# Row maxima of an attention as three more contraction rows, a longer score lead, and a pair loop written out

### What is the reference?

```python
xw = windows(layernorm_c(x))           # 7 x 7 windows of 8 x 8 pixels, 64 channels
q, k, v = split(xw @ qkv_w + qkv_b)
logits = mean(q) * SCALE @ mean(k).T   # window against window
r_idx = top_k(logits, 4)               # 4 windows of keys for each window of queries
attn = softmax(qh * SCALE @ kh)        # 8 heads of 8, 64 queries x 256 keys
out = attn @ vh + depthwise_conv3x3(v)
x = x + (out @ wo_w + wo_b)
t = x + mixer(layernorm_t(x))          # FFT filters of 16 images, one of 4 branches
```

### Which lines change?

`each`, its load and the second matmul of each pair go. Ksel and Qbd get three more partitions (96 to 98). Those of Ksel are set to -1 once; those of Qbd receive the three parts of the slot's maxima by one transfer, `lay_max`, which SP issues after the four transfers of Rb, so one matmul over 99 rows gives the shifted score. A slot's maxima have to be complete before its first transposed scores, so LEAD becomes 11 and split, transpose and copy happen once a slot, for the slot ahead, at w = 3 (POOL) and w = 4 (PE, DVE). Qbd's four buffers rotate evenly and are loaded three slots ahead. The hardware loop over duos 1 to 6 becomes eight copies of the body, with constants for register values.

```diff
-MCUT = 4
-LEAD = 6
+LEAD = 11
+TURN = 4
+Q_BUFS = 4
+SROWS = QROWS + MTR
...
         def bodies(...):
-            body(0, True, False)
-            with eng.Fori(1, duos - 1) as d:
-                body(Duo(d), False, False)
-            body(duos - 1, False, True)
+            for d in range(duos):
+                body(d, d == 0, d == duos - 1)
...
+            def lay_max(g):
+
+                hold(sp, "sp", mt_copied, g + 1)
+                sp.dma_start(Qbd[g % Q_BUFS][QROWS:SROWS, :, :, :, :].rearrange("t p w h x -> t (p w h x)"),
+                             MT[:, :, :].rearrange("r h x -> r (h x)")).then_inc(max_laid, 16)
...
                 if prev:
                     rsums_spread(g - 1, (u - 1) % 2)
+                ahead = g + Q_BUFS - 1
+                if g + 1 < duos * UNITS:
+                    lay_max(g + 1)
+                if ahead < duos * UNITS:
+                    hold(sp, "sp", q_stored, (ahead // UNITS + 1) * (6 * 16 * NWIN))
                     hold(sp, "sp", st_ready, g * NWIN)
-                    load_q(d, u + 2)
+                    load_q(ahead)
...
                 for w in range(NWIN):
-                    if w == 1:
-                        split_max(g, u, 1)
-                    if w == 5 and not (last and u == UNITS - 1):
-                        split_max(g + 1, (u + 1) % UNITS, 0)
+                    if w == TURN - 1 and not (last and u == UNITS - 1):
+                        split_max(g + 1)
...
+            for m in range(2):
+                nc.vector.memset(Ksel[m][QROWS:SROWS, :, :, :, :], -1.0).then_inc(signs_ready, 1)
...
+            def copy_max(g):
+                hold(dve, "dve", mt_ready, g + 1)
+                hold(dve, "dve", max_laid, g * 16)
...
-                    if w == 2:
-                        copy_max(g, 1)
+                    if w == TURN and not (last and u == UNITS - 1):
+                        copy_max(g + 1)
-                    if w == 6 and not (last and u == UNITS - 1):
-                        copy_max(g + 1, 0)
...
             def scores_t(g, u, w):
                 k = (u * NWIN + w) % 2
-                part = 0 if w < MCUT else 1
-                if w in (0, MCUT):
-                    hold(pe, "pe", mt_copied, g * 2 + part + 1)
+                if w == 0:
+                    hold(pe, "pe", max_laid, g * 16 + 16)
                 hold(pe, "pe", exp_done, g * NWIN + w - 1)
                 for c in range(2):
                     for p in range(HP):
-                        out = ps[:, ST0 + 2 * k + c, p * 128:p * 128 + 128]
-                        mm(out, Ksel[u % 2][:, w, p, 2 * c:2 * c + 2, :].rearrange("r k x -> r (k x)"), query(u, w, p),
-                           start=True, stop=False)
-                        last = mm(out, each[:, p * NWIN + w:p * NWIN + w + 1].broadcast_to([NMAX, 128]),
-                                  MT[part][:].rearrange("r h x -> r (h x)"), start=False, stop=True)
+                        last = mm(ps[:, ST0 + 2 * k + c, p * 128:p * 128 + 128],
+                                  Ksel[u % 2][0:SROWS, w, p, 2 * c:2 * c + 2, :].rearrange("r k x -> r (k x)"),
+                                  query(g, w, p, SROWS), start=True, stop=True)
                 last.then_inc(st_ready, 1)
...
-                    if w == 2:
-                        transpose_max(g, u, 1, held, (aw - 1) % NWIN if more else LAST)
-                    if w == 6 and not (last and u == UNITS - 1):
-                        transpose_max(g + 1, (u + 1) % UNITS, 0, held, (aw - 1) % NWIN if more else LAST)
+                    if w == TURN and not (last and u == UNITS - 1):
+                        transpose_max(g + 1, held, (aw - 1) % NWIN if more else LAST)
...
-                        if w == 2:
-                            hold(pe, "pe", mt_copied, g * 2 + 2)
-                        if w == 6:
-                            hold(pe, "pe", mt_copied, g * 2 + 3)
+                        if w == TURN:
+                            hold(pe, "pe", mt_copied, g + 2)
```

More of the change, by code:

```diff
@@ L67 @@
 CUTS = [(3, 0, 16), (3, 16, 16), (3, 32, 16), (3, 48, 16), (2, 0, 32), (2, 32, 32), (1, 0, 64), (0, 0, 64)]
[L71 to L91, removed]
 def at(n, size=1):
-    return bass.ds(value_of(n), size)
+    return slice(n, n + size)
 def attention(nc, x, qkv_w, qkv_b, lepe_w, wo_w, wo_b, mats, x2_dram, u_dram):
@@ L164, in attention @@
         idxrow = sb("idxrow", [1, 2, WINDOWS * TOPK], I32)
-        Qbd = [sb(f"Qbd{b}", [QROWS, HP, NWIN, 2, PX], BF16) for b in range(4)]
-        Ksel = [sb(f"Ksel{m}", [QROWS, NWIN, HP, TOPK, PX], BF16) for m in range(2)]
+        Qbd = [sb(f"Qbd{b}", [SROWS, HP, NWIN, 2, PX], BF16) for b in range(Q_BUFS)]
+        Ksel = [sb(f"Ksel{m}", [SROWS, NWIN, HP, TOPK, PX], BF16) for m in range(2)]
         Vsel = [sb(f"Vsel{m}", [128, NWIN, 2, HEADS, HD + 1]) for m in range(2)]
@@ L169, in attention @@
         Mr = sb("Mr", [128, HP, NWIN])
-        Mb = [sb(f"Mb{m}", [128, 3, HP, NWIN], BF16) for m in range(2)]
-        MT = [sb(f"MT{part}", [NMAX, 2, PX], BF16) for part in range(2)]
+        Mb = [sb(f"Mb{m}", [128, MTR, HP, NWIN], BF16) for m in range(2)]
+        MT = sb("MT", [NMAX, 2, PX], BF16)
         Pr = [sb(f"Pr{k}", [128, 2, HP, 2, PX]) for k in range(2)]
@@ L243, in attention @@
         xp_loaded = sem("xp_loaded")
-        q_loaded = [sem(f"q_loaded{b}") for b in range(4)]
+        q_loaded = [sem(f"q_loaded{b}") for b in range(Q_BUFS)]
         k_gathered = sem("k_gathered")
@@ L447, in _ @@
             hold(sp, "sp", cleared, 4)
-            for u in range(2):
-                load_q(0, u)
+            for u in range(Q_BUFS - 1):
+                load_q(u)
             sp.dma_start(vimg_dram[duos - 1, :, 0:PAD:PAD - 1, :], zero).then_inc(border_stored, 16)
@@ L641, in _ @@
                                          ACT.Copy)
-            nc.scalar.activation(identb[:, :], consts, ACT.Copy)
-            nc.scalar.activation(each[:, :], eachf, ACT.Copy).then_inc(w_ready, 1)
+            nc.scalar.activation(identb[:, :], consts, ACT.Copy).then_inc(w_ready, 1)
             regs = [act.alloc_register(f"act_win{k}") for k in range(TOPK)]
@@ L828, in _ @@
             nc.vector.memset(Vt[:], 1.0)
+            for m in range(2):
+                nc.vector.memset(Ksel[m][QROWS:SROWS, :, :, :, :], -1.0).then_inc(signs_ready, 1)
             nc.vector.memset(Rb[:, :], 1.0)
-            for m in range(2):
-                nc.vector.memset(Mb[m][:], 0.0)
             nc.vector.memset(ps[:, OB, :], 1.0).then_inc(bank_set, 1)
@@ L992, in _ @@
             for n in range(LEAD):
-                for half in halves(n):
-                    row_max(n, 0, n, half)
-            copy_max(0, 0)
+                for half in halves(n % NWIN):
+                    row_max(n, n // NWIN, n % NWIN, half)
+            copy_max(0)
             def slot(d, u, first, last):
@@ L1159, in variance2, with query, scores @@
                 mm(misc, ones64[:, :], Sq2[:, :], start=True, stop=True).then_inc(var2_ready, 1)
-            def query(u, w, p):
-                return Qbd[Q_BUF[u]][0:QROWS, p, w, :, :].rearrange("r h x -> r (h x)")
-            def scores(d, n, u, w, half):
+            def query(g, w, p, rows):
+                return Qbd[g % Q_BUFS][0:rows, p, w, :, :].rearrange("r h x -> r (h x)")
+            def scores(n, half):
+                g, w = n // NWIN, n % NWIN
                 if half == halves(w)[0]:
@@ L1237, in _ @@
             for n in range(LEAD):
-                for half in halves(n):
-                    scores(0, n, 0, n, half)
-            transpose_max(0, 0, 0, LEAD - 1, LEAD - 1)
+                for half in halves(n % NWIN):
+                    scores(n, half)
+            transpose_max(0, LEAD - 1, (LEAD - 1) % NWIN)
             def slot(d, u, first, last):
@@ L1285, in slot @@
                     if more:
-                        scores(ad, n, au, aw, halves(aw)[0])
+                        scores(n, halves(aw)[0])
                     if w > 0:
@@ L2024, in const_mats @@
     mats[1] = np.eye(128, dtype=np.float32)
-    for part in range(3):
-        mats[2, HP * NWIN * part:HP * NWIN * (part + 1), 0:HP * NWIN] = -np.eye(HP * NWIN)
     return mats
```

94 lines of the change are left out of this document (39 added, 55 removed).

### What does the profiler show before the change?

The page is one execution under the profiler, slowest core; times in us unless marked ns, Lnnn a source line. Parts: engine busy times, 40 slices in busy tenths (PEclk is TensorE's granted clock), DMA queues, the critical chain, the costliest instruction groups (busy, mean ns, idle before and its releaser), DMA issues. The chain is left out here.

```text
span 3867.0 us, 165897 instructions
## 1 busy us (share of the span) xinstructions
PE 3143.3 (81%) x54334; PEld 2208.7 (57%) x54334; DVE 2284.3 (59%) x3852; ACT 2164.8 (56%) x4973; POOL 1314.7 (34%) x4160
## 2 busy tenths in 40 slices
PE   4517988988898898889889988988988278999955
PEld 1205665666565566656656665665665037777755
DVE  2246687678567767766776786677665253333322
ACT  1105777767676676767767776766786132333300
POOL 1004455445445444544454454445442000000000
PEclk9999999999999999999999999999999577778867
DMA  2423544554454455345445544544421786777779
GB/s 77 120 71 101 144 114 104 140 130 105 117 135 112 98 139 133 98 105 144 123 99 133 139 104 103 141 118 103 83 43 46 121 267 124 148 147 149 151 206 285
DMA packets 819878, 485.17 MB, mean 125 GB/s; under 512 B 561945, under 2 KB 798874, under 8 KB 813882
## 3 DMA queue, kind: packets, MB, share of 16 engines
q1 hardware_dynamic: 756386, 408.10, 43.2%
q10 hardware_dynamic: 62720, 67.46, 7.1%
HBM read 264.58 MB, written 209.19 MB: 123 GB/s over the span
## 5 line engine op out<-in xcount | busy, mean ns | idle before, releaser
L565 POOL COPY Ksel<-Kexp 96x128 int32 x3136 | 977.0, 353 | 1089.3 <-PE ps L1194 953.3
L929 DVE TENSOR_REDUCE Mx<-ps 128x2 f32<-128x512 f32 x1568 | 1046.6, 683 | 331.6 <-PE ps L1172 325.9
L778 ACT ACTIVATE Pr<-ps 128x1024 f32<-128x1024 f32 x784 | 800.0, 1020 | 675.1 <-PE ps L1194 656.2
L698 ACT ACTIVATE Vsel<-Vpx 64x72 f32 x3136 | 815.5, 260 | 96.6 <-DMA Vpx<-v_dram 26.9
L1192 PE MATMUL ps<-Qbd,Ksel 96*128 96x128 bf16 x6272 | 836.8, 223 | 20.5 <-issue 19.0
L1194 PE MATMUL ps<-MT,each 84*128 84x128 bf16 x6272 | 837.0, 223 | 0.2 <-issue 0.2
L1192 PEld LDWEIGHTS ps<-Qbd,Ksel 96*128 96x128 bf16 x6272 | 625.7, 100 | 97.3 <-issue 89.2
L1194 PEld LDWEIGHTS ps<-MT,each 84*128 84x128 bf16 x6272 | 626.6, 100 | 87.4 <-issue 81.6
L1172 PE MATMUL ps<-Ksel,Qbd 96*128 96x256 bf16 x3136 | 622.7, 281 | 34.8 <-DVE MT L935 12.0
L1211 PE MATMUL ps<-Pr,Vsel 128*9 128x64 f32 x25088 | 510.9, 222 | 49.1 <-ACT O L706 41.6
L1211 PEld LDWEIGHTS ps<-Pr,Vsel 128*9 128x9 f32 x25088 | 368.7, 91 | 227.6 <-issue 226.9
(11 more groups left out here) (167 smaller groups left out, 3491.4 us busy)
## 6 DMA issues: line engine op xcount, KB each, us to landing
q_dram<-Pq SPq DMA_DIRECT2D x336, 112.0 KB, 2.1
k_dram<-Pk SPq DMA_DIRECT2D x336, 112.0 KB
Kexp<-k_dram ACTq DMA_DIRECT2D x112, 336.0 KB, 4.3
Qbd<-q_dram SPq DMA_DIRECT2D x224, 168.0 KB, 4.1
Vpx<-v_dram ACTq DMA_DIRECT2D x224, 126.0 KB, 3.0
s_dram<-S SPq DMA_DIRECT2D x8, 2048.0 KB, 13.5
Sin<-s_dram SPq DMA_DIRECT2D x64, 256.0 KB, 5.1
z_dram<-Zs SPq DMA_DIRECT2D x128, 128.0 KB, 2.4
```

The lines of the kernel that those rows point to most:

```text
L565: nc.gpsimd.tensor_copy(dst[:, w, :, k, :], src[:, :, bass.ds(win[k] * (PX // 2), PX // 2)])\
L698: nc.scalar.activation(Vsel[par][half, w, k // 2], Vpx[b][half, bass.ds(win[k], 1)], ACT.Copy).then_inc(v_gathered, 1)
L778: nc.scalar.activation(Pr[k][:].rearrange("q c p h x -> q (c p h x)"), ps[:, ST0 + 2 * k:ST0 + 2 * k + 2, :].rearrange("q a b -> q (a b)") ...
L929: nc.vector.tensor_reduce(Mx[u % 2][:, 2 * half:2 * half + 2, w], ps[:, half, :].rearrange("q (p k) -> q p k", p=2), AX.X, ALU.max).then_i ...
```

### What were the times without the change?

| what | value |
|---|---|
| median of three runs | 3829.89 us (3826.26 to 3839.05) |
| span of the profiled execution, first to last instruction | 3867.0 us |
| PE busy, matmuls | 3143.3 us (81%), 54334 |
| DVE, ACT, POOL busy | 2284.3 us (59%), 2164.8 us (56%), 1314.7 us (34%) |
| mean granted TensorE clock | 0.923 |

### What was predicted before the run?

It took Rb's round trip, not PE, to end last in most slots, so only the part from start to inversion could shrink. -60 - 50 - 19 - 20 + 13 + 38 = -98 us on 3867.0 gave 3769, as median 3733; range 3530 to 3880.

### What happened to the run time?

Faster: a run takes 2.9% less time than it did.

The changed kernel takes 3728.23 us (median of four runs, 3719.87 to 3741.91) against 3834.47 for the kernel before (four runs on the same chip): 0.9708 of it, 95% interval 0.9665 to 0.9752. The forecast was 3733. The medians differ by 106 us; the spans of the two profiled executions, 3867.0 and 3734.8, by 132.2, as the one before lies 37 above its median. The sum of the forecast had 98. So the time came out as forecast, while several terms of the sum did not, as the rest shows.

A forecast was written before the change was run, and what follows sets the result against it.

The forecast's parts named there:

- The loop: Duos 1 to 6 written out: back-edge pauses and low clock behind them go, -60 us (18 to 90).
- Half of the transpositions: One set a slot at steps 3 and 4, covered by DVE's wait for Rb: nothing; without cover some 50 us.
- Preparing slots: u = 0 to 7 of duos 0 to 6, 56 slots: removed matmuls give 0.9 us each, 50 us (22 to 84).
- Convolution slots: u = 8 to 13, 42 slots: removed matmuls give DVE's two waits before the inversion, 0.45 us each, 19 us (8 to 42).
- The last duo: 13 full slots of 19.2 us, nothing prepared there: 1.5 us each, 20 us (10 to 26).
- The clock: PE idles more with the same waits: six more low-clock slots at 6.4 us, +38 us (0 to 96).
- The rival that the kernel gets slower: Low clock in steps 1 to 5 of 42 convolution slots, 6.4 us each: median 3962; decides from 21 slots; chance 0.13.
- The start: LEAD 11: five more blocks and the first transfer before the first transposed scores, +13 us (10 to 17), nothing comes back.
- Transfer, 99 rows, memsets: Maxima's transfer lands with 1.9 to 3.5 us left, rows keep the pace, memsets fit DVE's idle time: cost nothing.
- PE as the bound: Rival: PE sets the pace, so all 368 us of removed matmuls arrive: median 3419; chance 0.12.
- hidden matmuls: Rival: the removed matmuls were hidden anyway, only the loop and the start count: median 3783; chance 0.12.
- The late transfer: Rival: maxima's transfer queues two us beyond its slack, every slot starts that much later: median 3953; chance 0.05.

The follow-up runs named there:

- matmuls_back: Changed kernel with each matmul of the transposed scores issued twice, so sixteen a step again: 3753.44 us, 0.9757 of the kernel before.
- loop_early_rb: loop_only with two buffers for Rb, the normalisation taking the one loaded a slot earlier (values of the wrong slot): 3759.22 us, 0.9762 of the kernel before.
- two_turns: matmuls_back with a second, dead transposition of the maxima at w = 2 and its copy, awaited by PE in that step: 3798.36 us, 0.9852 of the kernel before.
- conv_back: Changed kernel with the second, equal matmul only in slots u = 7 to 13 of duos 0 to 6: 3727.05 us, 0.9664 of the kernel before.
- filler_more: filler with dead matmuls in more of PE's waits (slot 6, logits in slot 8, last duo): 3693.31 us, 0.9599 of the kernel before.
- filler: Changed kernel with eight dead matmuls at each of three PE waits in convolution slots and last duo: 3718.10 us, 0.9654 of the kernel before.
- loop_only: Kernel before with the pair loop written out and nothing else changed: 3794.02 us, 0.9852 of the kernel before.

### Why the time was as forecast, and where the steps were not

The parts as the runs measured them: loop -57 us, lead with transfer and rows 0, halved transpositions -37, matmuls with the clock -13, together -107 of 3850, each good to some 7 to 13 us. The forecast had -60, +13, 0 and -51 on its own span. Two errors of about 37 us each, opposite in sign, cancelled, which was luck; the 13 us of the start, which a shorter last duo made up for, is most of what is left over.

- **The loop**, -60: right in size (57), though it was chosen between 18 and 90. The lower bound, pauses alone, was far off: the slot behind a back edge, whose low clock the prediction saw in one step, is 4.9 us longer as a whole.
- **Half of the transpositions**, at nothing: the step that failed most plainly. It was costed as cover behind Rb at w = 4. But one of the two sets stood at w = 2, ahead of the inversion, where by the prediction's own formula a slot can shrink; PE waited there for the copy in the same step. It is 37 us; that it is near the 50 named for the case without cover is luck, as it lies in the convolution slots at 1.0 us each (0.45 ahead of the inversion, 0.53 behind it) and hardly in the preparing ones (0.04), and not in all 112 at 0.45.
- **Preparing slots**, 0.9 us each: under-sized. matmuls_back against the changed kernel gives 24.03 - 22.93 = 1.1 (22.75, so 1.3, in its first trace). The failing step is "of which I count 0.3, as Rb lands late": in these slots Rb didn't end last (loop_early_rb), so the matmuls behind the inversion gave 0.73 to 0.93 there.
- **Convolution slots**, 0.45 us: the 0.30 ahead of the inversion is there, and the clock takes 1.1 to 1.4 behind it.
- **The last duo**, 1.5 us a slot: over-sized. The mean of its 13 full slots is 18.81 and 18.77 in the two traces of the changed kernel; with sixteen matmuls it is 19.10 in matmuls_back and 18.68 in two_turns, and conv_back, with the changed kernel's code there, has 18.45. So single traces scatter by as much as any gain. Slots without a low stretch took 17.4 to 17.8 us in the changed kernel's first trace and 18.2 to 18.8 in matmuls_back, some 0.8 less; the other eight, with 3.4 to 6.8 us at the low clock, took 18.5 to 20.5.
- **The clock**, +38: the sum was near (filler_more recovers 47 us), the working was not. Six slots at 6.4 us were charged; in fact all 42 slots from u = 8 on ran low for 3.4 to 10.2 us in the first trace (9 of the 42 in the kernel before had any), and that cost some 1.3 us each (22.09 in the changed kernel against 20.82 in filler). The 6.4 compared slot 8, long for its own chain of logits (25.05 us on average before), with a plain one. The rival that the kernel gets slower had the right mechanism and this wrong price, so that twice its 21 slots did not decide. By the Trainium skill, page "TensorE: Matmul & The Clock Gate", section "A second HAM failure mode: psum-queue depth-cycling", frequent short idle spells between groups of matmuls make the clock swing and cost throughput; the trace agrees, with 0.85 in a convolution slot of the changed kernel against 1.00 with the matmuls back.
- **The start**, +13: the first transposed scores came 10.8 us later (326.4 against 315.6). "Nothing comes back" failed: 3.6 us came back in the last two slots of two_turns, and its last duo as a whole is 10.7 us shorter, for a reason not found.
- **Transfer, 99 rows, memsets**, at nothing: right. Eight matmuls of 99 rows have their first and eighth start 0.39 us apart, 0.056 each; the memsets lie in DVE's idle time and move the first bias from 19.51 to 20.17:

```profile
3.75 6.03 DVE L797 MEMSET Ksel<- 3x7168 bf16 x1 [1.53 <-issue]
11.22 6.03 DVE L797 MEMSET Ksel<- 3x7168 bf16 x1 [1.44 <-issue]
...
20.17 0.16 DVE L802 COPY bq<-ps 128x1 f32<-128x1 f32 x1 [1.27 <-PE ps L1054]
```

- **PE as the bound** would have given 3419, **hidden matmuls** 3783; neither total came. In its own term the latter was nearer than the forecast: net of the clock the removed matmuls were worth some 13 us and not 51, though not because they were hidden. **The late transfer** did not occur.

Of the signs named as proof of error, two came: the wait for Rb shrank, and the clock of duos 1 to 6 fell under 0.97. They point at the two steps above, though the total hid them.

### What carries over to other kernels?

Ask of each kind of slot by itself which wait ends last: here Rb's round trip bounded convolution slots before and preparing slots after, and a sum of 77.0 us of waits for it (loop_only) was worth 35. A small hand-off that an engine awaits in the same step, ahead of the start of the slot's chain, can be worth more than thousands of removed matmuls. Where PE already waits for others, work taken from it may be paid back in clock; take the price from a slot of the same kind, and try dead matmuls in the waits.

### What did the runs show of the hardware that was not expected?

- Removing eight matmuls of 0.059 us from each step lowered the granted clock of the convolution slots from 1.00 to 0.85 in those shown; dead matmuls put back into the waits made the whole kernel 1.2% faster.
- A hardware loop of six long bodies cost 57 us over written-out code, three times its five visible pauses of some 3.6 us. The slot behind each back edge ran 8.5 to 13.6 us at the lower clock and took 27.3 us in place of 22.4. By the Trainium skill, page "Advanced Engine Details and Errata", section "Control Flow Timing", a branch takes about 51 ns and a compare with a branch about 108; the idle time at the back edge, 3.60 us, is far above that, and the measurement decides. Why preparing slots within the loop are 0.55 us longer as well was not tried.
